# Reordering the start of a fused attention and feed-forward kernel, and moving one small instruction and one staging tile in its steady state

## The chip, the cores and the metric

The kernel runs on one core of one Trainium2 chip. The metric is the device time of one execution in microseconds (us). Five engines work side by side, each through its own program in order: TensorE (PE; its weight loads are listed as PEld), VectorE (DVE), ScalarE (ACT), GpSimd (POOL), and SyncE (SP), which here only issues DMA transfers. They are tied together by semaphores: an instruction raises one when it is done (`then_inc`), and an engine stops at `wait_ge` until the count is reached.

## The reference, cut to what matters

```python
x = x + attn(layernorm(x))          # x: 16 batches x 1024 rows x 256
x = x + ffn(layernorm(x))

def attn(x):                        # Q = x Wq' + bq, K and V alike
    scores = (Q @ K') / 16 * mask   # mask: a fixed gaussian over the keys
    return softmax(scores) @ V @ Wo' + bo

def ffn(x):
    bw1 = mean(|w1|, axis=1) * sign(w1)    # w1: 1024 x 256
    bw2 = mean(|w2|, axis=1) * sign(w2)    # w2: 256 x 1024
    return gelu(x @ bw1' + b1) @ bw2' + b2
```

All is float32.

## The kernel before, in words

One batch is worked on at a time, B = 16 of them, each with T = 8 row tiles (`q`) of 128 rows, in two halves `n` of four tiles. Most products are made of three matmuls of high and low parts (`qh`/`ql`, `kh`/`kl`, `xnh`/`xnl`, and so on): ScalarE rounds the high part, VectorE or GpSimd subtracts it to get the low one. Everything is software-pipelined by hand: a function `batch(b, more)` stands in each engine's program and holds the rest of batch b and the first part of batch b + 1, in an order written out by hand. Nothing but these orders and the semaphores decides what runs when.

In one batch PE does: `scores(b, 4..7)` (L968, 12 matmuls each) mixed with `weigh_rows(b, 0, ...)` (L986, 24 steps of two matmuls: probabilities times values, first half); `queries(b + 1)` (L943); `project(b, 0)` (L1013); `weigh_rows(b, 1, ...)`; `turn_rows_ffn(b, 0)` (L1040); `hidden_pair(b, 0)` (L1054); `project(b, 1)`; `hidden_pair(b, 1..3)`; then scores of the next batch, `turn_rows_ffn(b, 1)`, the other hidden pairs and the `ffn_row`s (L1075). In `project` the first four matmuls of a tile need `yh`, the high part of the outputs (ACT, L520, `hi_outputs`), and the next two `yl`, the low part (DVE, L752, `lo_outputs`).

A softmax tile goes this way: `row_max` (DVE, L735), `exponentials` (ACT, L510, into one of three slots of `g`), `regroup_probs` (SP, L299: four DMAs into `regrouped(b, q)`), `turn_probs` (DVE, L747), `hi_probs` (ACT, L516), `lo_probs` (POOL, L391). Tile 7 of all batches but the last shares the slot of tile 3 in `probs` (`p_slot`, L197), but is regrouped into a tile of its own, `last_regrouped`, which lies over `kl`.

The layer norm of batch b + 2 is prepared inside batch b. DVE takes the statistics (L693, L698). POOL's `root_attention(b + 2)` (L394) raises variance plus epsilon to the power -0.5: L396, then L398, which raises `rstd1_set`. In POOL's order it stands behind `split_keys(b + 1, 0)` and `split_keys(b + 1, 1)` (L383), and the second of these waits for `kh`, which ACT makes (L495). DVE's `center_attention(b + 2)` (L700) waits for `rstd1_set` and multiplies minus the mean by it (L702); ACT uses the result in `normalize_attention(b + 2)` (L566).

Before the first batch there is a start of some 77 us in which weights are folded together, the signs of w1 and w2 are taken (`sw1`, `sw2`, by DVE), turned (PE) and copied (ACT), and the mean sizes `alpha1` and `alpha2` are summed (ACT, `mean_sizes`), while batch 0's softmax is under way.

Of the kernel before, what the change touches and what calls it, by code (L numbers as in the profile page):

```python
# [6 lines left out]
F32 = mybir.dt.float32  # L7
F32R = mybir.dt.float32r
ACT = mybir.ActivationFunctionType
# [23 lines left out]
def preln_attention_ffn(nc, x, Wq, bq, Wk, bk, Wv, bv, Wo, bo, w1, b1, w2, b2, mask, out):  # L33
# [15 lines left out]
    with ExitStack() as ctx:  # L49
# [10 lines left out]
        with ExitStack() as place:  # L60
            wq = sb("wq", [P, C, D], F32, place)
            wk = sb("wk", [P, C, D], F32, place)
            wkc = sb("wkc", [P, C, D], F32, place)
            rows = sb("rows", [J + 3 * C, P], F32, place)
            sb("gap_rows", [P, C * D - P], F32, place)
            sb("gap_a", [P, J // 2, D], F32, place)
            wv = sb("wv", [P, C, D], F32, place)
            wo = sb("wo", [P, C, D], F32, place)
            woT = sb("woT", [P, C, D], F32, place)
            bvb = sb("bvb", [P, C, P], F32, place)  # L70
            sb("gap_d", [P, C, P], F32, place)
            w2s = sb("w2s", [P, C, H], F32, place)
            sb("gap_kmf", [P, S], F32, place)
            sb("gap_j", [P, C, H], F32, place)
            sb("gap_b", [P, J // 2, D], F32, place)
            sw1 = sb("sw1", [P, J, D], F32, place)
            w1s = sb("w1s", [P, J, D], F32, place)
# [7 lines left out]
        kh = sb("kh", [P, N2, C, HALF], F32R)  # L85
        with ExitStack() as place:
            last_regrouped = sb("last_regrouped", [P, N2, S], F32, place)
        kl = sb("kl", [P, N2, C, HALF], F32R)
# [16 lines left out]
        with ExitStack() as place:  # L105
# [64 lines left out]
        x2_turned, x2h_set, x2l_set, hidden, gelu_set, gh_set, gl_set = (  # L170
            sem(n) for n in ("x2_turned", "x2h_set", "x2l_set", "hidden", "gelu_set", "gh_set", "gl_set"))
        ffn_summed, ffn_scaled, y_set, table_loaded = (
            sem(n) for n in ("ffn_summed", "ffn_scaled", "y_set", "table_loaded"))
# [37 lines left out]
        def regrouped(b, q):  # L211

            if q == T - 1 and b < B - 1:
                return last_regrouped[:, 0, :]
            return probs32[:, 0, p_slot(b, q), :]
# [62 lines left out]
        def _(sp):  # L278
# [20 lines left out]
            def regroup_probs(b, q):  # L299
                sp.wait_ge(exp_set, T * b + q + 1)  # L300
                if q == T - 1 and b == B - 1:
                    sp.wait_ge(kl_set, N2 * (b + 1))
                if b == 0 and q == 5:
                    sp.wait_ge(alphas_set, C)
                elif b > 0:
                    sp.wait_ge(ffn_summed, T * (b - 1) + q + 1)
# [58 lines left out]
        def _(pool):  # L365
# [68 lines left out]
            root_attention(1)  # L434
            lo_values(0)
            lo_probs(0, 0)
            lo_probs(0, 1)
# [34 lines left out]
        def _(act):  # L472
# [117 lines left out]
            act.wait_ge(n_summed, 1)  # L590
            act.activation(Nh[:].rearrange("p c d -> p (c d)"), ps[:, 7, :], ACT.Copy).then_inc(nh_set, 1)
            exponentials(0, 1)
            normalize_attention(1, range(0, 2))
            exponentials(0, 2)
            hi_probs(0, 0)
            exponentials(0, 3)
            normalize_attention(1, range(2, TH))
            hi_probs(0, 1)
            exponentials(0, 4)
            signs1(range(0, 2))  # L600
            exponentials(0, 5)
            hi_probs(0, 2)
            hi_probs(0, 3)
            signs1(range(2, 2 * C))
            normalize_attention(1, tiles_of(1))

            def mean_sizes():
                act.wait_ge(signs_set, 2)
                for c in range(C):
                    act.activation(w2s[:, c, :], w2s[:, c, :], ACT.Abs, scale=1.0 / H,  # L610
                                   accum_out=alpha2[:, c:c + 1]).then_inc(alphas_set, 1)
                for j in range(J):
# [9 lines left out]
            def batch(b, more):  # L622
# [8 lines left out]
                if b > 0:  # L631
                    exponentials(b, 5)
                if b == 0:
                    mean_sizes()
                hi_probs(b, 4)
                exponentials(b, 6)
# [51 lines left out]
        def _(dve):  # L688
# [49 lines left out]
            def turn_probs(b, q):  # L738

                dve.wait_ge(p_back[q % QUEUED], 16 * QUADS * ((T * b + q) // QUEUED + 1))  # L740
                if q == T - 1 and b < B - 1:
                    dve.wait_ge(pv_summed, N2 * b + 1)
                if b == 0 and q == 3:
# [64 lines left out]
            for t in range(T):  # L808
# [5 lines left out]
                                     op1=ALU.subtract).then_inc(ml_set, 1)  # L814
            dve.wait_ge(consts_set, 5)
            for c in range(C):
                dve.tensor_scalar(bvb[:, c, :], ones[:], bv_c[:, c:c + 1], None, ALU.mult).then_inc(bvb_set, 1)
            dve.tensor_copy(perm[:].rearrange("p (g r) -> p g r", r=QUAD),
                            ident[:].rearrange("p (r g) -> p g r", r=QUAD)).then_inc(perm_set, 1)
            for n in range(N2):  # L820
# [11 lines left out]
            dve.tensor_scalar(sw1[:], w1s[:], 0.0, None, ALU.is_lt).then_inc(neg_set, 1)  # L832
            row_max(0, 1)
            center_attention(1)
            dve.wait_ge(neg_set, 1)
            dve.scalar_tensor_tensor(out=sw1[:], in0=w1s[:], scalar=0.0, in1=sw1[:], op0=ALU.is_gt,
                                     op1=ALU.subtract).then_inc(signs_set, 1)
            row_max(0, 2)
            turn_probs(0, 0)
            row_max(0, 3)  # L840
            dve.wait_ge(nh_set, 1)
            dve.tensor_tensor(Nl[:].rearrange("p c d -> p (c d)"), ps[:, 7, :],
                              Nh[:].rearrange("p c d -> p (c d)").bitcast(F32), ALU.subtract).then_inc(nl_set, 1)
            turn_probs(0, 1)
            row_max(0, 4)
            dve.wait_ge(bias_summed, 1)
            dve.wait_ge(bcast_loaded, 16 * 2)
            dve.tensor_tensor(bias_bc[:], ps[:, 6, 0:D], bias_bc[:], ALU.add).then_inc(bias_set, 1)
            row_max(0, 5)
            turn_probs(0, 2)  # L850
            turn_probs(0, 3)
            dve.wait_ge(w2_loaded, 16)
            dve.tensor_scalar(sw2[:], w2s[:], 0.0, None, ALU.is_lt).then_inc(neg_set, 1)
            dve.wait_ge(neg_set, 2)
            dve.scalar_tensor_tensor(out=sw2[:], in0=w2s[:], scalar=0.0, in1=sw2[:], op0=ALU.is_gt,
                                     op1=ALU.subtract).then_inc(signs_set, 1)

            def batch(b, more):
# [18 lines left out]
                if b == 0:  # L877
                    dve.wait_ge(alphas_set, C)
                    for c in range(C):
                        dve.tensor_scalar(diag[:, c, :], ident[:], alpha2[:, c:c + 1], None, ALU.mult).then_inc(diag_set, 1)  # L880
                    dve.wait_ge(alpha2_spread, 1)
                    dve.tensor_copy(alpha2_bc[:], ps[:, QO_BANK, 0:D]).then_inc(alpha2_set, 1)
# [10 lines left out]
                if b + 2 < B:  # L893
                    stats_attention(b + 2, range(T))
                    aggregate_attention(b + 2)
                lo_rows_ffn(b, 0)
                lo_outputs(b, 1)
                invert_sums(b, 1)
# [15 lines left out]
                row_max(b + 1, 0)  # L914
                if b + 2 < B:
                    center_attention(b + 2)
                lo_rows_ffn(b, 1)
# [24 lines left out]
        def _(pe):  # L942
# [176 lines left out]
            last.then_inc(wo_turned, 1)  # L1119
            pe.wait_ge(woT_set, 1)  # L1120
            for m in range(C):
# [5 lines left out]
            def turn_signs1(pieces):  # L1127
                for k in pieces:
# [6 lines left out]
                    last.then_inc(signs_turned, 1)  # L1135

            pe.wait_ge(bvb_set, C)
# [3 lines left out]
            for q in range(TH):  # L1141
                scores(0, q)
            turn_signs1(range(0, 2))
            scores(0, 4)
# [10 lines left out]
            def turn_signs2(pairs):  # L1155
                for k in pairs:
                    if k == 0:
                        pe.wait_ge(signs_set, 2)
                    if k < 2:
# [9 lines left out]
            def batch(b, more):  # L1169
                if b == 0:  # L1170
                    weigh_rows(b, 0, range(0, 6))
                    scores(b, 6)
                    turn_signs2(range(0, 2))
                    weigh_rows(b, 0, range(6, 12))
# [5 lines left out]
                elif more:  # L1180
                    scores(b, 4)
                    weigh_rows(b, 0, range(0, 6))
                    scores(b, 5)
                    weigh_rows(b, 0, range(6, 12))
                    scores(b, 6)
                    scores(b, 7)
                    weigh_rows(b, 0, range(12, 24))
                else:
# [67 lines left out]
```

## Time and profile before

| | |
|---|---|
| time before | 1493.89 us, median of 3 runs (1493.57 to 1496.52) |
| the profiled execution's own time | 1493.89 us |
| its span, first to last instruction | 1492.1 us |
| granted TensorE clock, mean | 0.996 of full speed |
| PE, DVE, POOL, ACT busy | 1432.3, 1091.5, 1030.6, 884.7 us |

The span is what the views of the profile count in, from its start at 0; the 1.8 us between span and time lie around the program. Busy times are unions of the instructions' durations. Matmuls overlap their neighbours and their ends are modelled, so where one matmul starts says more than where it ends. In a timeline, a row with a count xN covers N instructions in a row, and what stands in brackets is the idle time of the engine ahead of it and what released it.

### The profile page before, as it was taken

Reading aid. Unit: us, or ns where it says so; the run is one execution under the profiler, and the core shown is the slowest. Engines: PE = TensorE matmul, PEld = TensorE weight load, DVE = VectorE, ACT = ScalarE, POOL = GpSimd, SP = SyncE. Lnnn points to the kernel's source line nnn. Section 1 sums busy time; section 2 is a strip of 40 time slices with the busy share of each in tenths; the row PEclk is TensorE's granted clock in tenths of the full one; section 3 lists DMA queues with packets and bytes.
Section 4 is the critical chain, followed back from the end, with each engine's and each line's share of the span. In section 5 each row is a group of like instructions: output and inputs, shape, how many; then the busy total and the mean of one; then the engine's idle time right before and its main releaser. Section 6 shows DMA issues by size and latency. Waiting matters only on the chain.

```text
span 1492.1 us, 21106 instructions
## 1 busy us (share of the span) xinstructions
PE 1432.3 (96%) x7709; PEld 1226.5 (82%) x7709; DVE 1091.5 (73%) x1576; ACT 884.7 (59%) x1238; POOL 1030.6 (69%) x1033
## 2 busy tenths in 40 slices
PE   7899999999999999999999999999999999999997
PEld 5678888888887888888888887888888888888876
DVE  7777877777867777776777877777876777876654
ACT  4766575666656566575665656566575655756442
POOL 4567767776677677767776677677767776676644
PEclk9999999999999999999999999999999999999998
DMA  6625507365271644607345271544707355171521
GB/s 204 112 72 85 142 18 121 89 92 134 46 145 36 111 116 74 152 11 120 96 86 141 36 136 56 106 121 64 158 8 125 100 85 142 28 127 44 83 60 29
DMA packets 107939, 138.50 MB, mean 93 GB/s; under 512 B 11822, under 2 KB 95164, under 8 KB 107836
## 3 DMA queue, kind: packets, MB, share of 16 engines
q1 hardware_dynamic: 107808, 137.15, 44.6%
q8 instruction: 61, 1.00, 0.3%
q14 instruction: 42, 0.34, 0.1%
q10 hardware_dynamic: 28, 0.01, 0.0%
HBM read 37.49 MB, written 16.78 MB: 36 GB/s over the span
## 4 chain that ended last, share of the span: by engine, by line
PE 67%; DVE 11%; POOL 6%; ACT 5%; DMA 5%; SPq 3%; issue 3%; DVEq 0%; POOLq 0%; ACTq 0%
PE ps L1007 22%; PE ps L981 16%; PE ps L1071 7%; PE ps L1084 6%; PE ps L1085 5%; DMA probs<-g 4%; POOL nmr L409 3%; SPq L308 3%; PE ps L1030 2%; DVE xin L764 2%; PE ps L1050 2%; POOL rstd L406 2%; DVE st L768 2%; DVE probs L747 2%; PE ps L961 2%
## 5 line engine op out<-in xcount | busy, mean ns | idle before, releaser
L391 POOL TENSOR_TENSOR probs<-probs 128x512 fp32r<-128x512 f32 x256 | 342.8, 1361 | 206.8 <-ACT probs L516 206.8
L1007 PE MATMUL ps<-probs,xnh 128*128 128x512 f32 x1024 | 283.6, 393 | 10.5 <-ACT probs L516 10.5
L1084 PE MATMUL ps<-sgn,probs 128*128 128x256 f32 x1024 | 250.7, 286 | 5.5 <-DVE ys L791 4.0
L1085 PE MATMUL ps<-sgn,probs 128*128 128x256 f32 x1024 | 248.9, 284 | 0.0
L1007 PEld LDWEIGHTS ps<-probs,xnh 128*128 128x128 f32 x1024 | 189.9, 188 | 52.4 <-issue 14.7
L516 ACT ACTIVATE probs<-probs 128x1024 fp32r<-128x1024 f32 x128 | 135.8, 1061 | 157.7 <-DVE probs L747 157.1
L747 DVE STREAM_TRANSPOSE probs<-probs 128x1024 f32<-128x1024 f32 x113 | 140.6, 1244 | 120.3 <-DMA probs<-g 120.2
L555 ACT ACTIVATE g<-ps,cols,alpha 128x512 f32<-128x512 f32 x256 | 182.6, 771 | 63.3 <-PE ps L1071 63.3
L510 ACT ACTIVATE g<-ps,nmax 128x1024 f32<-128x1024 f32 x128 | 142.1, 1111 | 113.8 <-DVE nmax L735 112.7
L1084 PEld LDWEIGHTS ps<-sgn,probs 128*128 128x128 f32 x1024 | 196.5, 192 | 11.0 <-DVE ys L791 5.4
L735 DVE TENSOR_REDUCE nmax<-ps 128x1 f32<-128x1024 f32 x128 | 155.1, 1212 | 68.0 <-PE ps L981 67.9
L1071 PE MATMUL ps<-rows_h,sgn 128*128 128x512 f32 x512 | 199.8, 390 | 0.0
L1071 PE MATMUL ps<-rows_l,sgn 128*128 128x512 f32 x512 | 199.8, 390 | 0.0
L1085 PEld LDWEIGHTS ps<-sgn,probs 128*128 128x128 f32 x1024 | 196.7, 192 | 0.6
L783 DVE TENSOR_TENSOR probs<-g,probs 128x1024 fp32r<-128x1024 f32 x128 | 184.2, 1439 | 4.4
L429 POOL TENSOR_TENSOR xin<-xin,ys 128x256 f32<-128x256 f32 x128 | 98.5, 775 | 103.5 <-DVE ys L791 103.3
L981 PE MATMUL ps<-kh,qh 128*128 128x512 f32 x512 | 160.1, 394 | 1.0 <-ACT g L510 1.0
L1007 PE MATMUL ps<-probs,xnl 128*128 128x512 f32 x512 | 158.9, 392 | 0.0
L981 PE MATMUL ps<-kl,qh 128*128 128x512 f32 x512 | 158.1, 390 | 0.0
L981 PE MATMUL ps<-kh,ql 128*128 128x512 f32 x512 | 157.9, 390 | 0.0
L532 ACT ACTIVATE regrouped_rows<-xin,nmr,rstd 128x256 f32<-128x256 f32 x128 | 71.8, 597 | 118.1 <-POOL nmr L409 118.1
L383 POOL TENSOR_TENSOR kl<-probs,kh 128x1024 fp32r<-128x1024 f32 x32 | 93.4, 2922 | 55.9 <-ACT kh L495 55.9
(115 smaller groups left out, 2723.8 us busy)
## 6 DMA issues: line engine op xcount, KB each, us to landing
probs<-g SPq DMA_DIRECT2D x452, 128.0 KB, 3.5
xrow<-in_L_attn_x_dram SPq DMA_DIRECT2D x32, 512.0 KB, 8.4
xin<-in_L_attn_x_dram SPq DMA_DIRECT2D x32, 512.0 KB, 8.7
out_dram<-xin SPq DMA_DIRECT2D x31, 512.0 KB, 4.2
regrouped_rows<-xn SPq DMA_DIRECT2D x120, 128.0 KB, 5.2
last_regrouped<-g SPq DMA_DIRECT2D x60, 128.0 KB, 3.4
w1s<-in_L_ffn_w_dram SPq DMA_DIRECT2D x1, 1024.0 KB, 8.0
w2s<-in_L_ffn_w_dram SPq DMA_DIRECT2D x1, 1024.0 KB, 10.2
```

Of the source, the lines that this page charges most:

```text
L391: pool.tensor_tensor(ptl(b, q)[:, half(n)], pt(b, q)[:, half(n)], pth(b, q)[:, half(n)].bitcast(F32), ALU.subtract).then_inc(ptl_set, 1)
L510: act.activation(exps(q).rearrange("p (i j r) -> p j i r", j=T, r=QUAD), slot(q % 2).rearrange("p h (j i r) -> p (h j) i r", j=TH, r=QUAD) ...
L516: act.activation(pth(b, q), pt(b, q), ACT.Copy).then_inc(pth_set, 1)
L555: last = act.activation(g[:, k % G_SLOTS, half(m)], ps[:, PAIR_BANK[k] + m, :], ACT.Gelu, bias=cols[:, j:j + 1], scale=alpha1[:, j:j + 1])
L735: dve.tensor_reduce(nmax[:, q:q + 1], slot(q % 2), mybir.AxisListType.XY, ALU.max, negate=True).then_inc(max_set, 1)
L747: dve.transpose(pt(b, q).rearrange("p (j g c) -> p g j c", j=T, c=QUAD), regrouped(b, q).rearrange("p (g j r) -> p g j r", j=T, r=QUAD)).t ...
L783: dve.tensor_tensor(hidden_part(1, n, js), val, hidden_part(0, n, js).bitcast(F32), ALU.subtract).then_inc(gl_set, 1)
L981: last = pe.matmul(ps[:, 2 * (q % 2) + n, :], part[:, c, tile(q)], keys[:, n, c, :], start=c == 0 and part is qh and keys is kh, stop=c == ...
L1007: last = pe.matmul(ps[:, PV_BANK + c, :], xv[:, j, tile(c)], probs[:, lo, first:first + TH, tile(j)], start=k == 0, stop=k == len(parts) - 1)
L1071: last = pe.matmul(ps[:, PAIR_BANK[k] + m, :], sgn1[:, c, tile(j)], part[:, n, c, :], start=c == 0 and part is rows_h, stop=c == C - 1 and ...
L1084: pe.matmul(bank, probs[:, 0, r, tile(j)], sgn2[:, j, :], start=j == 0, stop=False)
L1085: last = pe.matmul(bank, probs[:, 1, r, tile(j)], sgn2[:, j, :], start=False, stop=j == J - 1)
```

## The change

It has two parts. **In every batch:** (a) on DVE `center_attention(b + 2)` moves from behind `row_max(b + 1, 0)` up to just behind `lo_rows_ffn(b, 0)`, ahead of `lo_outputs(b, 1)`; (b) the tile `last_regrouped` goes away, tile 7 is regrouped into the slot of tile 3, and the wait for `pv_summed` moves from DVE's `turn_probs` to SP's `regroup_probs`; (c) on PE `scores(b, 7)` moves behind six more steps of `weigh_rows`. **At the start:** (d) the signs of w2 are taken by POOL in three instructions, the mean sizes of w2 are summed early by ACT, into a tile of their own, and SP's transfer for tile 5 waits for the signs in place of the sizes; (e) the orders of all engines in the start are rewritten: DVE finishes w1's signs before `row_max(0, 1)`, `bvb`, `perm`, `Nl` and `diag` move, PE runs `scores(0, 0)` ahead of the folding of Wv and Wo.

```diff
 def regrouped(b, q):
-    if q == T - 1 and b < B - 1:
-        return last_regrouped[:, 0, :]
     return probs32[:, 0, p_slot(b, q), :]
 def regroup_probs(b, q):                                   # SP
     sp.wait_ge(exp_set, T * b + q + 1)
-    if q == T - 1 and b == B - 1:
+    if q == T - 1 and b < B - 1:
+        sp.wait_ge(pv_summed, N2 * b + 1)
+    elif q == T - 1:
         sp.wait_ge(kl_set, N2 * (b + 1))
     if b == 0 and q == 5:
-        sp.wait_ge(alphas_set, C)
+        sp.wait_ge(signs2_set, 1)
...
 root_attention(1)                                          # POOL, start
 lo_values(0)
+pool.wait_ge(w2_loaded, 16)
+pool.tensor_scalar(sw2[:], w2s[:], 0.0, None, ALU.is_gt).then_inc(pos2_set, 1)
+pool.wait_ge(alphas_set, C)
+pool.wait_ge(pos2_set, 1)
+pool.tensor_scalar(w2s[:], w2s[:], 0.0, None, ALU.is_lt).then_inc(neg2_set, 1)
+pool.wait_ge(neg2_set, 1)
+pool.tensor_tensor(sw2[:], sw2[:], w2s[:], ALU.subtract).then_inc(signs2_set, 1)
 lo_probs(0, 0)
...
 exponentials(0, 0)                                         # ACT, start
 act.activation(Nh[:]..., ps[:, 7, :], ACT.Copy).then_inc(nh_set, 1)
+act.wait_ge(w2_loaded, 16)
+for c in range(C):
+    act.activation(junk2[:, c, :], w2s[:, c, :], ACT.Abs, scale=1.0 / H,
+                   accum_out=alpha2[:, c:c + 1]).then_inc(alphas_set, 1)
 exponentials(0, 1)
...
 def turn_probs(b, q):                                      # DVE
     dve.wait_ge(p_back[q % QUEUED], 16 * QUADS * ((T * b + q) // QUEUED + 1))
-    if q == T - 1 and b < B - 1:
-        dve.wait_ge(pv_summed, N2 * b + 1)
+    if b == 0 and q == 0:
+        dve.wait_ge(alphas_set, C)
...
 row_max(0, 0)                                              # DVE, start
 dve.wait_ge(w1_loaded, 16)
 dve.tensor_scalar(sw1[:], w1s[:], 0.0, None, ALU.is_lt).then_inc(neg_set, 1)
-row_max(0, 1)
-center_attention(1)
 dve.wait_ge(neg_set, 1)
 dve.scalar_tensor_tensor(out=sw1[:], in0=w1s[:], ...).then_inc(signs_set, 1)
+row_max(0, 1)
+center_attention(1)
+dve.wait_ge(consts_set, 5)
+for c in range(C):
+    dve.tensor_scalar(bvb[:, c, :], ones[:], bv_c[:, c:c + 1], None, ALU.mult).then_inc(bvb_set, 1)
...
 turn_probs(0, 3)
-dve.wait_ge(w2_loaded, 16)
-dve.tensor_scalar(sw2[:], w2s[:], 0.0, None, ALU.is_lt).then_inc(neg_set, 1)
-dve.wait_ge(neg_set, 2)
-dve.scalar_tensor_tensor(out=sw2[:], in0=w2s[:], ...).then_inc(signs_set, 1)
+dve.wait_ge(alphas_set, C)
+for c in range(C):
+    dve.tensor_scalar(diag[:, c, :], ident[:], alpha2[:, c:c + 1], None, ALU.mult).then_inc(diag_set, 1)
...
     # DVE, batch(b, more)
     lo_rows_ffn(b, 0)
+    if b + 2 < B:
+        center_attention(b + 2)
     lo_outputs(b, 1)
     invert_sums(b, 1)
...
     row_max(b + 1, 0)
-    if b + 2 < B:
-        center_attention(b + 2)
     lo_rows_ffn(b, 1)
...
     # PE, batch(b, more), b > 0
-    scores(b, 4)
-    weigh_rows(b, 0, range(0, 6))
-    scores(b, 5)
-    weigh_rows(b, 0, range(6, 12))
-    scores(b, 6)
-    scores(b, 7)
-    weigh_rows(b, 0, range(12, 24))
+    for i in range(TH):
+        scores(b, TH + i)
+        weigh_rows(b, 0, range(6 * i, 6 * i + 6))
```

## Rows read from the trace of the kernel before

**Rows 1.** The page, part 1: busy us (share of the span) and instructions of each engine.
```profile
PE 1432.3 (96%) x7709; PEld 1226.5 (82%) x7709; DVE 1091.5 (73%) x1576; ACT 884.7 (59%) x1238; POOL 1030.6 (69%) x1033
```

**Rows 2.** Stage table, one batch: busy us of each engine, PEclk.
```profile
706.80:796.90 90.10, 87.98 (x478) 75.70 (x477) 68.85 (x98) 54.79 (x78) 64.61 (x65) 1.00 0.44 94
```

**Rows 3.** Waits of PE: who released it, us in total, times, longest.
```profile
PE ps L1050 <- ACT regrouped_rows L532: 22.9, 16, 4.0
```

**Rows 4.** Timelines of DVE and ACT: the instruction that moves, and its reader.
```profile
742.91 0.24 DVE L702 SCALAR_TENSOR_TENSOR nmr<-mv,rstd 128x8 f32<-128x8 f32 x1
...
758.83 2.07 ACT L566 ACTIVATE xn<-xrow,nmr,rstd 128x256 f32<-128x256 f32 x4
```

**Rows 5.** Timeline of DVE in batch 7, around the second projection.
```profile
725.35 1.22 DVE L774 TENSOR_TENSOR rows_l<-ps,rows_h 128x1024 fp32r<-128x1024 f32 x1 [1.86 <-ACT rows_h L537]
728.99 1.22 DVE L752 TENSOR_TENSOR probs<-ps,probs 128x1024 fp32r<-128x1024 f32 x1 [2.42 <-ACT probs L520]
```

**Rows 6.** Timeline of POOL in batch 7, in the stretch of rows 5.
```profile
727.32 2.93 POOL L383 TENSOR_TENSOR kl<-probs,kh 128x1024 fp32r<-128x1024 f32 x1 [3.06 <-ACT kh L495]
...
730.48 1.65 POOL L398 TENSOR_TENSOR rstd<-ve,mhalf 128x8 f32<-128x8 f32 x1
```

**Rows 7.** Timeline of PE, start of the second projection of batch 7.
```profile
729.77 0.40 PE L1030 MATMUL ps<-Nl,probs 128*128 128x256 f32 x2
730.27 0.50 PE L1030 MATMUL ps<-Nh,probs 128*128 128x256 f32 x2
```

**Rows 8.** Timelines of DVE and POOL, the same place in batches 0 and 13.
```profile
99.91 1.23 DVE L752 TENSOR_TENSOR probs<-ps,probs 128x1024 fp32r<-128x1024 f32 x1 [2.45 <-ACT probs L520]
...
101.36 1.65 POOL L398 TENSOR_TENSOR rstd<-ve,mhalf 128x8 f32<-128x8 f32 x1
...
1269.31 1.23 DVE L752 TENSOR_TENSOR probs<-ps,probs 128x1024 fp32r<-128x1024 f32 x1 [2.42 <-ACT probs L520]
...
1270.81 1.65 POOL L398 TENSOR_TENSOR rstd<-ve,mhalf 128x8 f32<-128x8 f32 x1
```

**Rows 9.** Timelines of PE, DVE and SP around tile 7 of batch 7.
```profile
703.17 3.79 PE L1007 MATMUL ps<-probs,xnh 128*128 128x512 f32 x16
...
704.51 1.18 DVE L735 TENSOR_REDUCE nmax<-ps 128x1 f32<-128x1024 f32 x1
...
713.37 1.23 DVE L747 STREAM_TRANSPOSE probs<-last_regrouped 128x1024 f32<-128x1024 f32 x1
...
706.95 2.48 SPq L308 DMA_DIRECT2D last_regrouped<-g  x4
```

**Rows 10.** Stage table of the start; from PE's timeline, the first matmul of `queries(1)`.
```profile
28.00:53.00 25.00, 19.32 (x90) 14.88 (x89) 20.35 (x25) 15.04 (x24) 15.26 (x12) 1.00 0.72 118
53.00:78.00 25.00, 21.30 (x94) 16.94 (x95) 17.51 (x15) 17.35 (x39) 16.57 (x15) 0.93 0.51 98
...
77.58 0.47 PE L961 MATMUL ps<-rows_h,Mh 128*128 128x512 f32 x1 [0.61 <-DVE alpha_bc L882]
```

**Rows 11.** PE's longest idle times in its timeline, and stages with the granted clock.
```profile
10.49 1.97 PE L1097 MATMUL ps<-wkc,wq 128*128 128x256 f32 x8 [3.08 <-DVE wkc L805]
...
10.50:28.00 17.50, 13.94 (x73) 11.38 (x74) 14.03 (x29) 11.25 (x14) 5.96 (x3) 1.00 0.78 243
...
52.89 0.92 PE L1007 MATMUL ps<-probs,xnh 128*128 128x512 f32 x2 [4.30 <-ACT probs L516]
...
53.00:57.00 4.00, 4.00 (x11) 3.15 (x12) 3.98 (x2) 2.67 (x6) 4.00 (x2) 0.57 0.81 112
...
1459.57 1.97 PE L1050 MATMUL ps<-ident,regrouped_rows 128*128 128x128 f32 x8 [3.98 <-ACT regrouped_rows L532]
...
1459.50:1466.30 6.80, 5.29 (x23) 4.92 (x24) 3.05 (x3) 2.37 (x4) 1.44 (x3) 0.50 0.01 2
```

**Rows 12.** Timeline of DVE: two pairs of small scalings of one shape.
```profile
13.87 0.47 DVE L817 TENSOR_SCALAR bvb<-ones,cols 128x128 f32<-128x128 f32 x2
...
74.77 1.43 DVE L880 TENSOR_SCALAR ys<-ident,alpha 128x128 f32<-128x128 f32 x2
```

More of the change, by code:

```diff
@@ L73, in preln_attention_ffn @@
             sb("gap_kmf", [P, S], F32, place)
-            sb("gap_j", [P, C, H], F32, place)
+            junk2 = sb("junk2", [P, C, H], F32, place)
             sb("gap_b", [P, J // 2, D], F32, place)
@@ L85, in preln_attention_ffn @@
         kh = sb("kh", [P, N2, C, HALF], F32R)
-        with ExitStack() as place:
-            last_regrouped = sb("last_regrouped", [P, N2, S], F32, place)
         kl = sb("kl", [P, N2, C, HALF], F32R)
@@ L171, in preln_attention_ffn @@
             sem(n) for n in ("x2_turned", "x2h_set", "x2l_set", "hidden", "gelu_set", "gh_set", "gl_set"))
+        pos2_set, neg2_set, signs2_set = (sem(n) for n in ("pos2_set", "neg2_set", "signs2_set"))
         ffn_summed, ffn_scaled, y_set, table_loaded = (
@@ L594, in _, with mean_sizes1 @@
             exponentials(0, 2)
+            normalize_attention(1, range(2, TH))
             hi_probs(0, 0)
             exponentials(0, 3)
-            normalize_attention(1, range(2, TH))
+            signs1(range(0, 2))
             hi_probs(0, 1)
+            normalize_attention(1, range(TH, TH + 2))
             exponentials(0, 4)
-            signs1(range(0, 2))
+            normalize_attention(1, range(TH + 2, T))
+            hi_probs(0, 2)
+            signs1(range(2, 2 * C))
+            hi_probs(0, 3)
             exponentials(0, 5)
[L602 to L611, printed above, removed]
+            def mean_sizes1():
+                act.wait_ge(signs_set, 1)
                 for j in range(J):
@@ L632, in batch @@
                     exponentials(b, 5)
+                hi_probs(b, 4)
                 if b == 0:
-                    mean_sizes()
-                hi_probs(b, 4)
+                    mean_sizes1()
                 exponentials(b, 6)
@@ L814, in _ @@
                                      op1=ALU.subtract).then_inc(ml_set, 1)
[L815 to L819, printed above, removed]
             for n in range(N2):
@@ L837, in _ @@
                                      op1=ALU.subtract).then_inc(signs_set, 1)
+            row_max(0, 1)
[3 more added lines that the diff above has]
+                dve.tensor_scalar(bvb[:, c, :], ones[:], bv_c[:, c:c + 1], None, ALU.mult).then_inc(bvb_set, 1)
+            dve.wait_ge(nh_set, 1)
+            dve.tensor_tensor(Nl[:].rearrange("p c d -> p (c d)"), ps[:, 7, :],
+                              Nh[:].rearrange("p c d -> p (c d)").bitcast(F32), ALU.subtract).then_inc(nl_set, 1)
             row_max(0, 2)
@@ L848, in _ @@
             dve.tensor_tensor(bias_bc[:], ps[:, 6, 0:D], bias_bc[:], ALU.add).then_inc(bias_set, 1)
+            turn_probs(0, 2)
             row_max(0, 5)
-            turn_probs(0, 2)
             turn_probs(0, 3)
-            dve.wait_ge(w2_loaded, 16)
-            dve.tensor_scalar(sw2[:], w2s[:], 0.0, None, ALU.is_lt).then_inc(neg_set, 1)
-            dve.wait_ge(neg_set, 2)
-            dve.scalar_tensor_tensor(out=sw2[:], in0=w2s[:], scalar=0.0, in1=sw2[:], op0=ALU.is_gt,
-                                     op1=ALU.subtract).then_inc(signs_set, 1)
+            dve.wait_ge(alphas_set, C)
+            for c in range(C):
+                dve.tensor_scalar(diag[:, c, :], ident[:], alpha2[:, c:c + 1], None, ALU.mult).then_inc(diag_set, 1)
+            dve.tensor_copy(perm[:].rearrange("p (g r) -> p g r", r=QUAD),
+                            ident[:].rearrange("p (r g) -> p g r", r=QUAD)).then_inc(perm_set, 1)
             def batch(b, more):
@@ L877, in batch @@
                 if b == 0:
-                    dve.wait_ge(alphas_set, C)
-                    for c in range(C):
-                        dve.tensor_scalar(diag[:, c, :], ident[:], alpha2[:, c:c + 1], None, ALU.mult).then_inc(diag_set, 1)
                     dve.wait_ge(alpha2_spread, 1)
@@ L1119, in _ @@
             last.then_inc(wo_turned, 1)
+            scores(0, 0)
             pe.wait_ge(woT_set, 1)
@@ L1135, in turn_signs1 @@
                     last.then_inc(signs_turned, 1)
+            scores(0, 1)
+            scores(0, 2)
+            turn_signs1(range(0, 2))
             pe.wait_ge(bvb_set, C)
@@ L1140, in _ @@
             last.then_inc(bias_summed, 1)
-            for q in range(TH):
-                scores(0, q)
-            turn_signs1(range(0, 2))
+            scores(0, 3)
             scores(0, 4)
@@ L1157, in turn_signs2 @@
                     if k == 0:
-                        pe.wait_ge(signs_set, 2)
+                        pe.wait_ge(signs2_set, 1)
                     if k < 2:
@@ L1171, in batch @@
                     weigh_rows(b, 0, range(0, 6))
+                    turn_signs2(range(0, 2))
                     scores(b, 6)
-                    turn_signs2(range(0, 2))
                     weigh_rows(b, 0, range(6, 12))
```

3 lines of the change are left out of this document (removed).

## The prediction, made before the changed kernel ran

> **What bounds the kernel now.** I read the page first: PE is busy 1432.3 us, 96% of the span of 1492.1, and the next engine 73% [rows 1]. So the kernel is bound by PE's stream of matmuls, and an edit counts by the time in which it makes PE stand still, or lets it go on. Then the table by stage: a batch takes 90.1 us, of which PE is busy 88.0 at a granted clock of 1.00 [rows 2]; there are only about two microseconds a batch to win. The largest of PE's waits is the one of `turn_rows_ffn` for the normalised rows, 22.9 us over 16 batches, 1.4 us each [rows 3]. Last I went to the timelines of DVE, POOL and PE at each place where the diff moves something, and asked what is due there within a few tenths of a microsecond.
>
> **(a) `center_attention` moved up on DVE.** This is the part that decides. The instruction is tiny, 0.24 us [rows 4], but it waits for POOL. In batch 7 DVE is done with `lo_rows_ffn(b, 0)` (L774) at 725.35 + 1.22 = 726.57 and next does `lo_outputs(b, 1)` (L752) at 728.99 [rows 5]. In the changed order `center_attention(b + 2)` stands between the two, and it needs L398 of POOL, which ends at 730.48 + 1.65 = 732.13 [rows 6]. POOL can't be earlier: L398 stands behind the second `split_keys`, which itself started at 727.32, released by ACT's `kh`, and took 2.93 [rows 6]; nothing in the diff touches that chain. So L752 starts after 732.13 in place of 728.99, that is 3.14 us later; 0.15 us more for the small instruction and the hand-over (an estimate: L702 took 0.24 with others around it) make 3.3 us.
>
> Who waits for L752? It writes `yl`, and PE's projection reads it. PE starts the matmuls on `yh` at 729.77, which end at 730.17, and the ones on `yl` at 730.27, just behind the end of L752 at 730.21 [rows 5, 7]. PE has already done the hidden pair that stood ahead, so it has no cover at all: the whole 3.3 us becomes a standstill of PE. Behind L752 on DVE are also `invert_sums`, the four `add_attention`s of the second half and the splits of the hidden layer, and PE's `turn_rows_ffn(b, 1)`, already late by 1.4 us [rows 3], hangs on these. They shift by the same 3.3 us as PE does, so that wait neither shrinks nor grows.
>
> Is it every batch? The edit applies where b + 2 < 16, so in 14 batches, 0 to 13. In batch 0 L398 ends at 103.01 and L752 starts at 99.91, 3.10 apart; in batch 13 they are 1272.46 and 1269.31, 3.15 apart [rows 8]. The pattern is the same from end to end: 14 x 3.3 = 46.2 us. And the gain against it is nothing: in its old place the instruction ran at 742.91, long after POOL was done, and its only reader, ACT's `normalize_attention`, starts at 758.83 [rows 4], 16 us later.
>
> **(b) `last_regrouped` removed.** DVE's wait for `pv_summed` becomes SP's, ahead of the four DMAs, and behind them in SP's queue are the stores of batch b - 1 and the loads for b + 1 and b + 2. SP is released now by the exponential and issues from 706.95 [rows 9]. `pv_summed` comes with the last of the 16 matmuls that end at 703.17 + 3.79 = 706.96 [rows 9]: the same moment. So the DMAs and all behind them leave less than 0.1 us later, and DVE asks for them only at 713.37 [rows 9], 6.4 us on, of which the issues take 2.48. What hides it is `queries(b + 1)` and the first tile of the projection. Cost 0 a batch; were that cover gone it would be some 0.1.
>
> **(c) `scores(b, 7)` six steps later.** 12 matmuls change places, about 2.7 us (the 16 from 703.17 start over some 3.6 us, 0.227 each [rows 9]). Scores 7, which ended ahead of the last 24 matmuls, now end ahead of the last 12: at about 706.96 - 12 x 0.227 = 704.2. DVE takes its maximum at 704.51 [rows 9], so 0.3 us are left, and no wait is removed either. 0, with 0.2 a batch as the bound on the losing side; and even a late tile 7 would have 6 us of cover as in (b).
>
> **(d) and (e), the start.** From 28 to 78 us PE is idle for 5.7 + 3.7 = 9.4 us [rows 10], and 3.4 us of it at half the clock cost 1.7 more (0.57 over 4 us [rows 11]); so at the very most 11 us can be won. Following the new orders by hand: `scores(0, 0)` gets ahead of the folding (about 1 us earlier), w2's two sign instructions leave DVE, tile 5's transfer no longer waits for sums that ACT made late, so `queries(1)` comes some 2 to 4 us earlier. Against it: `row_max(0, 1)` now stands behind both of w1's sign instructions, and with it the second exponential; and POOL gets three instructions of 2048 elements a partition which the trace doesn't show. By L383, 2.93 us for 1024 elements [rows 6], one takes at most 5.9 us; half of this for one that reads one tile is the lower bound, so 9 to 18 us together, on POOL, which had them free there; `lo_probs(0, 3)` needs to be ready only for the seventeenth step of the first `weigh_rows`. They can hit DVE, though. The two scalings of 128 x 128 took 0.47 us where POOL had nothing to do, and 1.43 us at 74.77 beside POOL's additions [rows 12]: here small DVE instructions are held up by POOL's long ones. `bvb` and `diag` now stand beside the longest POOL instructions of the whole kernel, which can cost 1 to 5 us in front of `row_max(0, 2)`. I take -1 for the whole start, between -6 and +5.
>
> The Trainium skill says the same of such pairs more strictly (SBUF — State Buffer, section "SBUF: two separate sides"): the port that VectorE and GpSimd share is locked for a whole instruction and the other engine blocks fully. By that rule `bvb` would wait out a POOL instruction and the start would end about +2 rather than -1; the trace agrees in that 0.47 became 1.43 [rows 12], but no row shows which of the new pairs meet.
>
> **The clock.** The new standstill of PE is 730.27 + 3.3 - 730.17 = 3.4 us a batch. The trace has three of that order: 3.08 us ahead of 10.49, with the clock at 1.00 from 10.5 to 28 us, and 4.30 and 3.98, after each of which the granted clock was half for a while: in 53 to 57 us it is 0.57, that is 3.4 us at half, 1.7 us lost; from 1459.5 to 1466.3 it is 0.50, in the thin end of the last batch [rows 11]. 3.4 lies between, nearer to the one without a fall. The bounds are 0 and 14 x 1.7 = 24 us. I take two falls, 3.4 us: a choice between the ends, near the lower.
>
> **The sum.** 1493.89 (the profiled execution's own time, its span 1492.1 and 1.8 around it, which is also the median of the runs) + 46.2 + 0 + 0 - 1 + 3.4 = 1542.5; I say 1542 us.
>
> **The rivals.**
> - *The clock falls at most of the stalls.* For it: the standstill is within 0.6 us of one that led to a fall. Against: it is nearer to 3.08. Time: 1539 plus 9 to 14 falls of 1.7, 1554 to 1563.
> - *Part of the stall is taken up.* If ACT, POOL and the gelus get ahead while PE stands, the 1.4 us wait at L1050 could go, and 14 x 1.4 = 20 us come back: 1520 to 1525. Against it: that wait hangs on DVE's own `add_attention`, which is held up with the rest.
> - *Faster.* The stall doesn't occur: that takes a POOL that finishes L398 3.1 us earlier, before 728.99, for instance if L383 (2.93) ran far ahead of where the trace has it. Then only the start is left, with what the freed DVE gives: 1493.9 - 1 to - 8, about 1490. The point where this turns is L398 ending before L752's release; I see nothing that moves either.
> - *No change.* The same without a gain at the start: 1493 to 1495.
>
> **How the numbers follow.** My forecast, 3.3 us in 14 batches with few falls, own range 1534 to 1554: 0.76. Falls at most stalls: 0.12. Taken up in part: 0.06. Faster: 0.04. No change: 0.02. The range 1532 to 1562 leaves out the last three and the very top. Within 0.2% (3 us) a measurement of this kernel can't tell from no change; so faster 0.04, same 0.02, slower 0.94.
>
> **What would show it.** The changed profile should have POOL's rstd (L398) as the releaser of DVE's nmr (L702) in 14 places, 5.5 us each in DVE's waits; L752 right behind it; PE L1030 waiting some 3.4 us for DVE L752 14 times, 46 to 48 us in all; a batch of 93.4 us in place of 90.1; the wait at L1050 still about 1.4 us each. `queries(1)`, now from 77.58 [rows 10], should start within some 5 us of that. PEclk shows how many of the stalls are followed by a half clock. I am wrong if L752 doesn't wait, or if DVE's wait is there and PE's isn't.

## The result, and the profile after

The changed kernel takes 1560.55 us (median of 4 runs, 1556.55 to 1562.83) against 1495.18 us for the kernel before on the same chips: a ratio of 1.0434, with a 95% interval of 1.041 to 1.0459. It is 65 us slower. The forecast said 1542, its range 1532 to 1562.

The page of the changed kernel, its span and part 1, answers to [rows 1]:

```profile
span 1558.9 us, 21094 instructions
...
PE 1465.9 (94%) x7709; PEld 1258.8 (81%) x7709; DVE 1098.1 (70%) x1574; ACT 885.6 (57%) x1238; POOL 1045.1 (67%) x1036
```

PE runs the same 7709 matmuls, yet it is busy 33.6 us longer and idle the rest of the 66.8 us that the span grew. Busy time that grows with the same instructions means a slower clock: the mean granted clock is 0.970, where it was 0.996. PE's waits (who released it, us in total, times, longest) say where the idle time is; the third row here answers to the row of [rows 3]:

```profile
PE ps L1032 <- DVE probs L759: 47.1, 15, 3.3
...
PE ps L1145 <- DVE bvb L842: 5.0, 1, 5.0
...
PE ps L1052 <- ACT regrouped_rows L537: 11.2, 11, 4.0
```

The first is a wait that hardly existed before (one of 0.5 us in the whole kernel, in the last batch, and that one is among the 15). L1032 is the projection, L759 is `lo_outputs` (L1030 and L752 before). In batch 7, on DVE, on POOL and on PE (three timelines, answering to [rows 5], [rows 6] and [rows 7]):

```profile
761.62 1.23 DVE L781 TENSOR_TENSOR rows_l<-ps,rows_h 128x1024 fp32r<-128x1024 f32 x1 [1.43 <-ACT rows_h L542]
768.43 0.17 DVE L709 SCALAR_TENSOR_TENSOR nmr<-mv,rstd 128x8 f32<-128x8 f32 x1 [5.59 <-POOL rstd L396]
768.51 1.22 DVE L759 TENSOR_TENSOR probs<-ps,probs 128x1024 fp32r<-128x1024 f32 x1
```

```profile
766.75 1.65 POOL L396 TENSOR_TENSOR rstd<-ve,mhalf 128x8 f32<-128x8 f32 x1
```

```profile
766.04 0.40 PE L1032 MATMUL ps<-Nl,probs 128*128 128x256 f32 x2
769.79 0.80 PE L1032 MATMUL ps<-Nh,probs 128*128 128x256 f32 x2 [3.35 <-DVE probs L759]
```

DVE stands for 5.59 us until POOL's rstd, released at 766.75 + 1.65 = 768.40, takes 0.08 us for the instruction that was moved, and only then writes the low outputs; PE stands for 3.35 us behind it. And the two matmuls after the standstill take 0.80 us where they took 0.50 [rows 7]. In eight of the 14 places they did; in the other six these two still took 0.50 or 0.51, and the fall, where there was one, came a little later. The stage table of 7 us from each of the 14 places shows it (after the busy times, the next number is the granted clock); four of the 14 rows:

```profile
111.30:118.30 7.00, 5.63 (x29) 5.37 (x30) 4.68 (x13) 0.75 (x2) 1.10 (x3) 0.76 0.00 0
204.90:211.90 7.00, 5.62 (x24) 5.52 (x25) 4.06 (x10) 0.72 (x2) 0.61 (x2) 0.55 0.00 0
...
393.40:400.40 7.00, 5.65 (x35) 5.16 (x36) 5.34 (x14) 1.02 (x3) 1.40 (x4) 1.00 0.00 0
...
768.40:775.40 7.00, 5.61 (x24) 5.52 (x25) 4.06 (x10) 0.71 (x2) 0.61 (x2) 0.52 0.01 2
```

The clock fell to its lower level, 1.2 of 2.4 GHz, at 13 of the 14 standstills: eight rows are at 0.76, which is 3.4 us at half, five at 0.52 to 0.58, up to 6.7 us at half, and one, in batch 3, is at 1.00.

The start got longer too. `queries(1)` begins at 85.89 where it began at 77.58 [rows 10], though 1.7 of these 8.3 us were lost before the first query already: it starts at 18.30 us where it was 16.63, with a granted clock of 0.83 from 10 to 20 us where it was 1.00. That differs from one execution to the next: in experiment 4, whose start is that of the changed kernel, the clock is at 1.00 there. DVE in the start:

```profile
40.38 5.52 DVE L842 TENSOR_SCALAR bvb<-ones,cols 128x128 f32<-128x128 f32 x2
45.83 0.67 DVE L844 TENSOR_TENSOR Nl<-ps,Nh 128x512 fp32r<-128x512 f32 x1
46.42 1.21 DVE L742 TENSOR_REDUCE nmax<-ps 128x1 f32<-128x1024 f32 x1
```

and POOL at the same time:

```profile
40.38 5.38 POOL L435 TENSOR_SCALAR sw<-w2s 128x2048 f32<-128x2048 f32 x1
45.92 5.37 POOL L438 TENSOR_SCALAR w2s<-w2s 128x2048 f32<-128x2048 f32 x1 [0.17 <-POOL sw L435]
51.37 4.61 POOL L440 TENSOR_TENSOR sw<-sw,w2s 128x2048 f32<-128x2048 f32 x1
```

The two scalings of `bvb`, 0.47 us in [rows 12], took 5.52: they start with POOL's first sign instruction and end just after it. Behind them are the next maximum, its exponential, and PE, which waits 5.0 us for `bvb` (the second row of PE's waits above). PE's timeline there, and the stage table of the 7 us behind the wait:

```profile
45.96 2.08 PE L1145 MATMUL ps<-woT,bvb 128*128 128x256 f32 x4 [4.99 <-DVE bvb L842]
```

```profile
46.00:53.00 7.00, 7.00 (x19) 5.56 (x20) 3.09 (x4) 3.13 (x5) 6.92 (x2) 0.58 0.36 75
```

So this standstill, too, was followed by a fall of the clock, 0.58 over 7 us.

From `queries(1)` of batch 0 to that of batch 14 the kernel before takes 89.99 us a batch, this one 94.10: 14 x 4.11 = 57.5 us. With 8.3 in the start and 1.0 at the end this is the whole growth of the span, 66.8.

### The profile page after: what moved, and what is told of

The parts are those of the page before. It is cut to its first block, busy times and chain, and to the rows that moved or that the text cites. A ratio compares the mean times of both kernels' runs of the same rounds, so it can differ in the third digit from the quotient of the medians.

```text
span 1558.9 us, 21094 instructions
## 1 busy us (share of the span) xinstructions
PE 1465.9 (94%) x7709; PEld 1258.8 (81%) x7709; DVE 1098.1 (70%) x1574; ACT 885.6 (57%) x1238; POOL 1045.1 (67%) x1036
## 4 chain that ended last, share of the span: by engine, by line
PE 70%; POOL 9%; DVE 7%; ACT 6%; DMA 3%; SPq 2%; issue 2%; DVEq 0%; POOLq 0%; ACTq 0%
PE ps L1009 19%; PE ps L983 17%; PE ps L1073 9%; PE ps L1086 6%; PE ps L1032 6%; PE ps L1087 5%; POOL kl L381 3%; DMA probs<-g 3%; POOL nmr L407 2%; SPq L306 2%; PE ps L1052 2%; ACT kh L500 2%; PE ps L963 2%; PE ps L964 2%; PE ps L966 2%
## 5 line engine op out<-in xcount | busy, mean ns | idle before, releaser
L754 DVE STREAM_TRANSPOSE probs<-probs 128x1024 f32<-128x1024 f32 x128 | 158.8, 1241 | 109.6 <-DMA probs<-g 108.2
L1032 PE MATMUL ps<-Nh,probs 128*128 128x256 f32 x512 | 114.1, 334 | 48.4 <-DVE probs L759 47.1
```

Source lines behind the costliest of these rows:

```text
L754: dve.transpose(pt(b, q).rearrange("p (j g c) -> p g j c", j=T, c=QUAD), regrouped(b, q).rearrange("p (g j r) -> p g j r", j=T, r=QUAD)).t ...
L1032: last = pe.matmul(bank, part[:, c, tile(at)], N[:, c, :], start=k == 0 and c == 0, stop=k == 2 and c == C - 1)
```

## The experiments

Each runs against the kernel before on the same chip; times are medians, and the ratio stands with its 95% interval.

**1. The moved instruction put back.**

```diff
--- the changed kernel (DVE)
                 lo_rows_ffn(b, 0)
-                if b + 2 < B:
-                    center_attention(b + 2)
                 lo_outputs(b, 1)
...
                 row_max(b + 1, 0)
+                if b + 2 < B:
+                    center_attention(b + 2)
                 lo_rows_ffn(b, 1)
```

> The changed kernel with one edit undone: center_attention(b + 2) on VectorE back behind row_max(b + 1, 0). Theory (the wait for GpSimd's rstd, with the clock falls it causes, is all that the steady state lost; the start lost 8): all 14 waits of L1032 go, the clock doesn't fall in the batches, a batch takes 90.1 us again, time about 1503 us (1560.5 less 14 x 4.1). Rival 1 (the moved wait for pv_summed or the later scores(b, 7) cost too): a batch stays above 90.3 us, time over 1506. Rival 2 (the start has no share): 1495.

Measured: 1502.54 us, against 1495.99; ratio 1.0048 (1.0031 to 1.0064). A batch takes 89.92 us on the mean of 14, and one of them shows the old pattern, with the old wait (stage table and PE's waits):

```profile
716.30:806.20 89.90, 87.94 (x478) 75.69 (x477) 66.25 (x98) 55.09 (x78) 65.07 (x65) 1.00 0.44 94
```

```profile
PE ps L1052 <- ACT regrouped_rows L537: 22.9, 16, 4.0
```

So one instruction of 0.24 us, moved, carries 58 of the 65 us. It also settles (b) and (c): both are still in this kernel, and its batches are no longer than before, so together they cost nothing. What is left, 6.5 us, is the start.

**2. The moved instruction alone,** the same two hunks the other way round, in the kernel before.

> The kernel before with one edit alone: center_attention(b + 2) moved up between lo_rows_ffn(b, 0) and lo_outputs(b, 1). Theory: batches of 94.2 us, 14 waits of about 3.3 us, clock falls at most of them, time about 1552 us (1495 + 57). Rival (it takes the other edits too): under 1545.

Measured: 1553.09 us; ratio 1.0383 (1.0368 to 1.0399). A batch takes 94.11 us. PE's wait for L752 is there as in the changed kernel:

```profile
PE ps L1030 <- DVE probs L752: 47.2, 15, 3.3
```

The edit needs none of the others to do its harm.

**3. The instruction stays, what it waits for comes earlier.**

```diff
--- the changed kernel (POOL)
                 if more:
                     split_keys(b + 1, 0)
-                    split_keys(b + 1, 1)
                 if b + 2 < B:
                     root_attention(b + 2)
+                if more:
+                    split_keys(b + 1, 1)
```

> The changed kernel with center_attention left where the change puts it, but on GpSimd root_attention(b + 2) ahead of split_keys(b + 1, 1), where GpSimd stood idle for 3 us, so that what it waits for is ready at about 726.2 on the time scale of batch 7, when VectorE gets there at 726.6. Theory (only the wait counts, not the place): 1503 us, as with the instruction put back. Rival (the place itself costs, through VectorE's order or the port): over 1510.

Measured: 1502.1 us; ratio 1.0048 (1.0031 to 1.0065). The timelines of POOL and DVE in batch 7:

```profile
731.39 1.65 POOL L396 TENSOR_TENSOR rstd<-ve,mhalf 128x8 f32<-128x8 f32 x1
734.21 2.92 POOL L381 TENSOR_TENSOR kl<-probs,kh 128x1024 fp32r<-128x1024 f32 x1 [1.17 <-ACT kh L501]
```

```profile
733.37 0.16 DVE L710 SCALAR_TENSOR_TENSOR nmr<-mv,rstd 128x8 f32<-128x8 f32 x1
735.87 1.22 DVE L760 TENSOR_TENSOR probs<-ps,probs 128x1024 fp32r<-128x1024 f32 x1 [2.34 <-ACT probs L526]
```

The rstd ends at 733.04, DVE gets there at 733.37, and L760 waits for ACT as it always did. The place costs nothing; the wait was all. POOL's program had a hole of the right size all along.

**4. The standstill filled with matmuls whose result nobody reads.** They start where the bank is free and the next hidden pair overwrites them.

```diff
--- the changed kernel (PE, project)
                         if i == 0 and part is yl:
+                            if n == 1 and b + 2 < B:
+                                for _ in range(14):
+                                    pe.matmul(ps[:, 0, :], sgn1[:, 0, tile(0)], rows_h[:, 0, 0, :],
+                                              start=True, stop=True)
                             pe.wait_ge(yl_set, N2 * b + n + 1)
```

> The changed kernel with 14 matmuls more in each of the 14 batches, on a PSUM bank that is free there, ahead of PE's wait for the low outputs; their result is overwritten unread. They fill 14 x 0.23 = 3.2 us of the 3.35 us standstill. Theory (the clock falls cost 0.8 us a batch net, since the slow stretch also swallows the wait at turn_rows_ffn): no fall in the batches, batches of 93.4 us, time about 1549. Rival 1 (the falls are paid elsewhere by other waits and cost nothing net): 1560. Rival 2 (they cost their full 1.7 to 3.4 us each): 1527 to 1538.

Measured: 1546.15 us; ratio 1.0338 (1.0323 to 1.0354). That is 14.4 us less than the changed kernel, for 196 more matmuls. PE around the place, one batch of the stage table, and the wait that the slow clock had hidden:

```profile
758.87 3.36 PE L1032 MATMUL ps<-rows_h,sgn 128*128 128x512 f32 x14
762.36 0.51 PE L1036 MATMUL ps<-Nh,probs 128*128 128x256 f32 x2
```

```profile
735.70:828.50 92.80, 91.08 (x492) 78.19 (x491) 66.14 (x98) 55.05 (x78) 64.99 (x64) 1.00 0.42 91
```

```profile
PE ps L1056 <- ACT regrouped_rows L537: 23.2, 16, 4.0
```

The matmuls behind the place take 0.51 again, the clock is at 1.00 in this batch and in the 13 others, and a batch takes 93.06 us where it took 94.10. The standstill alone is worth 3.1 us a batch and the fall of the clock another 1.0 net. Its gross price is higher: in the 14 rows of the changed kernel's table of 7 us, of which four are shown above, the clock's shortfall adds up to 29 us. Part of that comes back: PE's wait at `turn_rows_ffn` went from 22.9 us to 11.2 in the changed kernel, because a slow PE arrives later at the rows that it would have waited for, and it is back at 23.2 here. Both rivals, no cost and full cost, are out.

**5. The same wait two instructions later.**

```diff
--- the kernel before (DVE)
                 lo_outputs(b, 1)
+                if b + 2 < B:
+                    center_attention(b + 2)
                 invert_sums(b, 1)
```

(and out of its old place, as in the change)

> The kernel before with center_attention(b + 2) moved up less far: behind lo_outputs(b, 1), ahead of invert_sums(b, 1). It waits for the same rstd, ready at 732.13 in batch 7, but PE's low outputs are already written; late by 0.5 us is only add_attention (731.81), and behind it the wait at turn_rows_ffn(b, 1). Theory: 14 x 0.5 = 7 us, about 1503 us, no clock falls. Rival (any wait for the rstd on VectorE costs in full, some 2 us a batch): 1524. Rival (0.5 us is taken up): 1496.

Measured: 1504.58 us; ratio 1.0057 (1.0043 to 1.007), 90.56 us a batch. DVE in batch 7:

```profile
738.65 0.17 DVE L702 SCALAR_TENSOR_TENSOR nmr<-mv,rstd 128x8 f32<-128x8 f32 x1 [1.96 <-POOL rstd L398]
738.73 0.18 DVE L757 RECIPROCAL rinv<-ps 128x4 f32<-128x4 f32 x1
738.95 0.48 DVE L764 SCALAR_TENSOR_TENSOR xin<-ps,rinv,xin 128x256 f32<-128x256 f32 x1
```

DVE stands 1.96 us here, and 8.5 us are lost in all, 0.6 in each of 14 batches: what counts is not how long DVE stands but how late the next thing is that somebody waits for. By moving one line down by one call, the loss falls from 57 to 8.5 us.

**6. The start: `bvb` back where POOL is idle,** with the instruction of experiment 1 put back too.

```diff
--- the changed kernel (DVE, start)
                                      op1=ALU.subtract).then_inc(ml_set, 1)
+            dve.wait_ge(consts_set, 5)
+            for c in range(C):
+                dve.tensor_scalar(bvb[:, c, :], ones[:], bv_c[:, c:c + 1], None, ALU.mult).then_inc(bvb_set, 1)
             for n in range(N2):
                 lo_rows(0, n)
...
             center_attention(1)
-            dve.wait_ge(consts_set, 5)
-            for c in range(C):
-                dve.tensor_scalar(bvb[:, c, :], ones[:], bv_c[:, c:c + 1], None, ALU.mult).then_inc(bvb_set, 1)
```

> The changed kernel with center_attention put back, and in the start bvb back behind Ml too, ahead of GpSimd's sign instructions. Theory (the two scalings of bvb took 5.5 us because GpSimd's first sign instruction, 5.4 us, held the port, and PE and row_max(0, 2) waited): the start loses its 5.0 us wait of PE and comes out level with before or 2 us better, 1494 to 1497 us. Rival (the start is late for w1's signs ahead of row_max(0, 1) or for the sums of w2): 1500 to 1503, as without this edit.

Measured: 1495.86 us, against 1496.07; ratio 0.9996 (0.9988 to 1.0005). No difference. DVE in the start, and PE at the matmuls that read `bvb`:

```profile
13.72 0.48 DVE L824 TENSOR_SCALAR bvb<-ones,cols 128x128 f32<-128x128 f32 x2
...
37.34 0.68 DVE L844 TENSOR_TENSOR Nl<-ps,Nh 128x512 fp32r<-128x512 f32 x1
37.94 1.21 DVE L742 TENSOR_REDUCE nmax<-ps 128x1 f32<-128x1024 f32 x1
```

```profile
37.64 1.03 PE L1145 MATMUL ps<-woT,bvb 128*128 128x256 f32 x4
```

0.48 us again, PE doesn't wait for `bvb`, its four matmuls take 1.03 in place of 2.08, and the 6.5 us are gone. So the whole loss of the start came from two scalings of 128 x 128 behind one long POOL instruction: by PE's wait of 5.0 us and by the fall of the clock behind it. How the 6.5 us divide between the two no run separates. Everything else in the rewritten start is worth nothing in sum.

**7 and 8. Does PE's old wait at `turn_rows_ffn(b, 1)` cost time?** The transposes wait tile by tile, once in the kernel before (7) and once in that of experiment 6 (8).

```diff
--- the kernel before (PE, turn_rows_ffn)
-                pe.wait_ge(xn2_set, T * b + TH * (n + 1))
+                if n == 0:
+                    pe.wait_ge(xn2_set, T * b + TH * (n + 1))
...
                 for t in tiles_of(n):
+                    if n == 1:
+                        pe.wait_ge(xn2_set, T * b + t + 1)
                     for c in range(C):
```

> The kernel before with turn_rows_ffn(b, 1) waiting tile by tile for the normalised rows instead of for all four: six of eight transposes lie in the 1.3 us in which PE stands. Theory (that wait is on the path, as forecast when it was said to shift with the stall): 0.75 us a batch, about 1484 us. Rival (the hidden pairs then wait that much longer for ScalarE and VectorE): 1496.

> The two edits of e6 (center_attention and bvb back) and the transposes tile by tile of e8, together. Theory: they add, 1482 to 1485 us. Rival (they don't): as the better of the two.

Measured: (7) 1494.38 us, ratio 0.9988 (0.9977 to 0.9998); (8) 1495.3 us, ratio 0.9996 (0.9985 to 1.0008). About 0.1% or 1.7 us in (7), where 11 were expected, and no difference in (8), which has the same edit; so even the 0.1% is hardly clear of noise. PE in (7), its waits:

```profile
PE ps L1053 <- ACT regrouped_rows L532: 11.9, 17, 2.3
...
PE ps L1074 <- DVE rows_l L774: 4.7, 15, 0.3
```

The wait was halved, 22.9 to 11.9 us, and part of it came back at once at the next hidden pair, which waits for `lo_rows_ffn` on DVE, 0.3 us each with its hand-over. What becomes of the rest of the 11 us these rows don't show.

**9. What makes that wait: GpSimd held up by VectorE's copies.**

```diff
--- the kernel before (DVE)
+                dve.wait_ge(nmr2_set, T * (b + 1))
                 split_pair(b, 0)
                 split_pair(b, 1)
-                split_pair(b, 2)
                 if not more:
+                    split_pair(b, 2)
                     split_pair(b, 3)
...
                 lo_rows_ffn(b, 1)
+                split_pair(b, 2)
                 split_pair(b, 3)
```

> The kernel before with one wait more on VectorE: ahead of the first split of the hidden layer it waits until GpSimd has made the last nmr of the batch, and split_pair(b, 2) moves behind lo_rows_ffn(b, 1). In the kernel before, GpSimd's three steps for tiles 6 and 7 take 0.55 + 1.81 + 3.05 us beside VectorE's copies, and 0.20 + 0.70 + 0.50 for tiles 4 and 5 where no copy runs. Theory (the copies hold the port that GpSimd needs; the 1.3 us wait of turn_rows_ffn(b, 1) hangs on that): the three steps take 1.4 us, the wait goes, 15 x 1.3 us or somewhat more are won, about 1476 us. Rival (VectorE's wait of 1.7 us is late for the splits, and the next wait takes over, as with the transposes tile by tile): 1490 to 1500.

Measured: 1517.82 us; ratio 1.0141 (1.0116 to 1.0165). The theory held for POOL's three steps and failed for the time. The steps, first in the kernel before (tiles 6 and 7 of batch 7), then here:

```profile
736.32 0.55 POOL L404 TENSOR_TENSOR ve<-mv,eps 128x2 f32<-128x2 f32 x1 [0.61 <-DVE mv L770]
736.95 1.81 POOL L406 TENSOR_TENSOR rstd<-ve,mhalf 128x2 f32<-128x2 f32 x1
738.86 3.05 POOL L409 TENSOR_SCALAR nmr<-mv,rstd 128x1 f32<-128x1 f32 x2
```

```profile
749.27 0.19 POOL L404 TENSOR_TENSOR ve<-mv,eps 128x2 f32<-128x2 f32 x1 [0.97 <-DVE mv L770]
749.54 0.70 POOL L406 TENSOR_TENSOR rstd<-ve,mhalf 128x2 f32<-128x2 f32 x1
750.35 0.50 POOL L409 TENSOR_SCALAR nmr<-mv,rstd 128x1 f32<-128x1 f32 x2
```

5.4 us of POOL became 1.4, and PE's wait at the transposes 1.8 us in all. But PE's waits then read:

```profile
PE ps L1086 <- DVE ys L791: 20.7, 18, 1.4
PE ps L1073 <- DVE rows_l L774: 18.7, 15, 1.6
```

Two waits of about the size of the old one each (they were 4.0 us and nothing): DVE, held back on purpose, is late for the hidden pair and again for the last products. It is also slower once it goes on. Its first copy behind the wait, beside POOL's next subtraction:

```profile
750.88 1.77 DVE L781 CAST probs<-g 128x1024 fp32r<-128x1024 f32 x1 [1.69 <-POOL nmr L409]
```

In the kernel before the same copy took 0.66 us, at 736.15, beside POOL's small steps. The hold-up was in part turned round, not removed.

**10, 11 and 12. Three tries for a faster version:** the wait of 9 in the kernel of 6 (10); the wait of 9 with the rows put first on ACT and DVE (11); that order without the wait (12).

```diff
--- the kernel before (ACT)
+                if more:
+                    hi_rows_ffn(b, 1)
                 gelu_pairs(b, range(3, 4))
-                hi_rows_ffn(b, 1)
+                if not more:
+                    hi_rows_ffn(b, 1)
--- (DVE; the first line in 11 alone)
+                dve.wait_ge(nmr2_set, T * (b + 1))
                 split_pair(b, 0)
+                if more:
+                    lo_rows_ffn(b, 1)
                 split_pair(b, 1)
...
                 scale_outputs(b, 0, more)
-                split_pair(b, J - 1)
+                split_pair(b, J - 2)
                 scale_outputs(b, 1, more)
+                split_pair(b, J - 1)
```

> The changed kernel with center_attention and bvb put back, and the wait and the order of e9. Theory: the start is worth nothing either way, so as e9, about 1476 us. Rival: the start's 0.2 us or the later scores(b, 7) add up to a difference of over 2 us from e9.

> The wait of e9 on VectorE, and what was late next there put first: on ScalarE hi_rows_ffn(b, 1) ahead of the fourth gelu pair, on VectorE lo_rows_ffn(b, 1) right behind split_pair(b, 0), the maximum and the other splits behind it, and the first two scale_outputs a split earlier. Theory: neither turn_rows_ffn(b, 1), nor hidden_pair(b, 4), nor the ffn rows wait; a batch takes about 88.8 us, time about 1477. Rival (a next wait of the same size appears, VectorE and GpSimd being held up by each other's port in turn): 1490 to 1505.

> The same order as e11 without the added wait for GpSimd's nmr. The wait of turn_rows_ffn(b, 1) stays, 1.3 us a batch. Theory: as before or slightly better, 1490 to 1496, and e11 less than this by what the port costs. Rival (order alone does it): equal to e11.

Measured: (10) 1514.46 us, ratio 1.0125 (1.0108 to 1.0142), some 3 us below (9), but the two intervals overlap; (11) 1538.18 us, ratio 1.0288 (1.0274 to 1.0302); (12) 1535.59 us, ratio 1.027 (1.0256 to 1.0285). Both expectations missed by far: (11) was to be about 1477, (12) 1490 to 1496. (12) has no added wait on DVE and is as slow, so it is the new order that costs. In (11) PE waits for ACT's gelus, which I had put second, and in (12) it waits for them just as long (22.9 us):

```profile
PE ps L1078 <- ACT g L555: 23.1, 15, 1.5
```

None beats the kernel before; of all kernels here only (7) lies below it by more than its interval, by the 0.1% above. Whatever these orders put first, something else that PE needs comes late by one to two microseconds.

## Why the prediction came out as it did, point by point

- **The stall itself: right.** It was to be 14 waits of 3.3 us, 46.2 in all; the profile has 15 for that line, 47.1 us in total, at most 3.3, of which 0.5 was there before. What they cost with the clock kept up is a little less, 3.07 us a batch or 43 in all (experiment 4). DVE was to stand 5.5 us for POOL's rstd: it stood 5.59 in batch 7. Experiments 1 to 3 show it from three sides: undo it, do it alone, or remove only what it waits for.
- **"They shift by the same 3.3 us as PE does, so that wait neither shrinks nor grows": wrong at the lower clock, right without it.** 11.2 us in the changed kernel, 23.2 with the clock kept up (experiment 4), against 22.9 before.
- **The clock: the term was mis-sized.** "I take two falls, 3.4 us." There were 13 in the batches, and they cost 14.4 us net (experiment 4). I reasoned by distance: 3.4 us of standstill lay nearer to 3.08, which had passed without a fall, than to 3.98 and 4.30. Three single cases were too few for that, and standstills of 3.28 to 3.35 us ended both ways, 13 times with a fall and once without. The rival "the clock falls at most of the stalls" held, and its time was 1554 to 1563; I gave it 0.12. That its time fits is in part luck: 13 falls at its 1.7 us would be 22 us, 8 more than they cost net, and its start was 7.5 us too low.
- **The start: the term was mis-sized, and its range was too narrow.** "I take -1 for the whole start, between -6 and +5"; it is +6.5 (experiment 1 against before, with experiment 6 to name the cause). I had the mechanism and its place, `bvb` beside the longest POOL instructions, but set its price at 1 to 5 us and then set against it a gain of 2 to 4 us from the new orders. The two scalings took 5.1 us longer, about a whole POOL instruction, PE's wait for them was 5.0, a fall of the clock came behind it that I had not counted at this place, and the gain was nothing in sum. The Trainium skill's rule (SBUF — State Buffer, "SBUF: two separate sides"), by which the shared port is locked for a whole instruction, describes the 5.52 beside the 5.38 us; the trace agrees. The +2 that I had worked out beside that rule was still short of the +6.5, by the gain that didn't come and by the clock.
- **(b) and (c): right.** No cost, the two together: experiment 1 keeps both and has batches of 89.92 us against 89.99.
- **The sum.** With the terms as measured, 1495.2 + 43 + 14.4 + 6.5 = 1559, against 1560.55. The terms that were worked out from rows of both engines, 46.2 for the stall and 0 for (b) and (c), held within about 3 us; both terms for which I chose a value between two ends were low, by 11 and by 7.5 us. The result lies in the stated range of 1532 to 1562 near its top, and outside the forecast's own range of 1534 to 1554: what carried it in was the room left for the rival.

## What to carry to other kernels

A short instruction that waits for another engine costs not its own time but the lateness of the first thing behind it in its queue that somebody needs: read, for the new place, when its operand is ready and when the next instruction is due, and take the difference. If the waiting engine can't be moved, look for a hole in the other one's program (experiment 3). A standstill of PE of some three microseconds in every round can have a second price, the clock; here it was paid 13 times in 14.

## What the runs showed of the hardware that I had not expected

- The granted clock fell at 13 of 14 standstills of 3.28 to 3.35 us; the time at half was 3.4 us in eight of them and some 6 to 7 us in five. Fourteen matmuls in the gap kept it up, and that was 14.4 us faster than standing still.
- Two DVE scalings of 128 x 128 took 5.52 us beside a POOL instruction of 5.38 us and 0.48 us without one. It goes the other way round as well: POOL's nmr for two tiles took 3.05 us beside DVE's copies and 0.50 without.
- On POOL a float32 comparison of 128 x 2048 with a constant took 5.38 us, and a subtraction of two such tiles 4.61. Reading one tile instead of two made it no cheaper, so "half of this" as my lower bound was wrong.
